# Adding the exponentials of the two key tiles on GpSimd ahead of the row sums' product

### Which function is being tuned?

```python
def layer0(x, emb, ...):
    scale, shift = jnp.split(emb @ W_emb + b_emb, 2, axis=-1)
    xn = rms_norm(x, g_norm) * (1.0 + scale) + shift
    q, k, v = ...                      # xn @ W_qkv, 16 heads of 32
    q, k = rms_norm(q, g_q), rms_norm(k, g_k)
    logits = jnp.einsum('bhqd,bhkd->bhqk', q, k) * d ** (-0.5)
    attn = jax.nn.softmax(logits, axis=-1)
    o = jnp.einsum('bhqk,bhkd->bhqd', attn, v)
    ...
    return o + o @ W_out
x = x + layer0(x, cond)
x = x + layer1(x, cond)
```

### What does the change do?

GpSimd adds the two key tiles of each head's exponentials into a tile `e_sum` (four of them, 128x256), first in its slot; the row sums' product then runs over that one tile instead of two. `weighted_v` waits for the four sums of its group ahead of both products. The tiles `e` become seven with a table of which head uses which, so that `exp` waits for the product of the group that used the tile last. The first step of `o_norm` writes over the sums in PSUM in place of a tile of its own, so the next group's product waits for the third step instead of the second. Two small tiles of layer 1 become one.

```diff
+E_BUFFER = (0, 1, 2, 3, 4, 5, 6, 0, 1, 2, 3, 4, 5, 6, 2, 3)
+E_SUM = (0, 1, H)
...
+def groups_before(h):
+    return [k for k in range(h - H, h) if E_BUFFER[k] == E_BUFFER[h]][-1] // G + 1
...
+            def key_tiles(b, h):
+                pool.wait_ge(a_e, at(b, H, h + 1))
+                wait(pool, p_o, at(b, NG, h // G))
+                tiles = e[E_BUFFER[h]]
+                g_.tensor_tensor(e_sum[h % G][:], tiles[:, 0], tiles[:, 1], ALU.add).then_inc(g_esum, 1)
+
             for s in range(FIRST, LAST):
+                for b, h in due(s, *E_SUM):
+                    key_tiles(b, h)
...
-                wait(act, p_o, at(b, NG, h // G - 1))
-                a.activation(e[h % (2 * G)][:].rearrange("p t n -> p (t n)"), ps_logit[:],
+                wait(act, p_o, at(b, NG, groups_before(h)))
+                a.activation(e[E_BUFFER[h]][:].rearrange("p t n -> p (t n)"), ps_logit[:],
...
-                v.scalar_tensor_tensor(out=o_t[:], in0=dens, scalar=-1.0, in1=o, op0=ALU.mult,
+                v.scalar_tensor_tensor(out=dens, in0=dens, scalar=-1.0, in1=o, op0=ALU.mult,
                                        op1=ALU.mult).then_inc(v_oy, 1)
...
-                v.scalar_tensor_tensor(out=o, in0=o_t[:], scalar=2.0, in1=o, op0=ALU.add,
+                v.scalar_tensor_tensor(out=o, in0=dens, scalar=2.0, in1=o, op0=ALU.add,
...
             def weighted_v(b, g):
 
-                wait(pe, v_oy, at(b, 2 * NG, 2 * g))
+                wait(pe, v_o, at(b, NG, g))
+                pe.wait_ge(g_esum, at(b, H, G * (g + 1)))
                 pe.wait_ge(a_e, at(b, H, G * (g + 1)))
                 pe.wait_ge(a_v, at(b, 2, 2))
-                for cols, weights in ((slice(0, N), None), (slice(N, 2 * N), ones_col)):
-                    for t in range(NT):
-                        for k in range(G):
-                            h = G * g + k
-                            lhsT = v_all[b % 2][:, t, h * HD:(h + 1) * HD] if weights is None else weights[:]
-                            ins = mm(ps_o[k * HD:(k + 1) * HD, cols], lhsT, e[h % (2 * G)][:, t, :],
-                                     start=(t == 0), stop=(t == NT - 1))
+                for t in range(NT):
+                    for k in range(G):
+                        h = G * g + k
+                        mm(ps_o[k * HD:(k + 1) * HD, 0:N], v_all[b % 2][:, t, h * HD:(h + 1) * HD],
+                           e[E_BUFFER[h]][:, t, :], start=(t == 0), stop=(t == NT - 1))
+                for k in range(G):
+                    ins = mm(ps_o[k * HD:(k + 1) * HD, N:2 * N], ones_col[:], e_sum[k][:], start=True, stop=True)
                 ins.then_inc(p_o, 1)
```

More of the change, by code:

```diff
@@ L21 @@
 NEG = 1e30
+E_BUFFER = (0, 1, 2, 3, 4, 5, 6, 0, 1, 2, 3, 4, 5, 6, 2, 3)
+NE = max(E_BUFFER) + 1
 FIRST, LAST = -46, (B - 1) * H + 44
@@ L150, in build @@
         heads_dram = [nc.dram_tensor(f"heads_dram{g}", [P, 4, N], F32, kind="Internal").ap() for g in range(NG)]
-        o_t = sb("o_t", [P, N])
         o_hi = sb("o_hi", [P, NG, N], F32R)
@@ L155, in build @@
         ones_col = sb("ones_col", [P, HD])
-        e = [sb(f"e{k}", [P, NT, N]) for k in range(2 * G)]
+        e = [sb(f"e{k}", [P, NT, N]) for k in range(NE)]
+        e_sum = [sb(f"e_sum{k}", [P, N]) for k in range(G)]
         head_ms = sb("head_ms", [P, 4, H])
@@ L187, in build @@
         e1 = [sb(f"e1_{q}", [P, S1]) for q in range(QT)]
-        min1 = sb("min1", [P, QT])
-        sum1 = sb("sum1", [P, QT])
+        rows1 = sb("rows1", [P, 2 * QT])
+        min1, sum1 = rows1[:, 0:QT], rows1[:, QT:2 * QT]
         e1_hi = sb("e1_hi", [P, QT, S1], F32R)
@@ L232, in build @@
         v_recip1 = sem("v_recip1")
-        g_xhi, g_xlo, g_kgain, g_nt, g_y, g_olo, g_xn, g_x, g_pad0, g_pad = map(
-            sem, ["g_xhi", "g_xlo", "g_kgain", "g_nt", "g_y", "g_olo", "g_xn", "g_x", "g_pad0", "g_pad"])
+        g_xhi, g_xlo, g_kgain, g_nt, g_y, g_olo, g_xn, g_x, g_pad0, g_pad, g_esum = map(
+            sem, ["g_xhi", "g_xlo", "g_kgain", "g_nt", "g_y", "g_olo", "g_xn", "g_x", "g_pad0", "g_pad", "g_esum"])
         block = ctx.enter_context(nc.Block())
```

### What did one profiled run look like?

The page is one execution under the profiler, slowest core; times in us unless marked ns, Lnnn a source line. Parts: engine busy times, 40 slices in busy tenths (PEclk is TensorE's granted clock), DMA queues, the critical chain, the costliest instruction groups (busy, mean ns, idle before and its releaser), DMA issues.

```text
span 540.5 us, 8857 instructions
## 1 busy us (share of the span) xinstructions
PE 451.5 (84%) x2877; PEld 320.3 (59%) x2877; DVE 308.5 (57%) x600; ACT 289.4 (54%) x646; POOL 150.4 (28%) x315
## 2 busy tenths in 40 slices
PE   5488688799988999889987998899889977976754
PEld 1266566487666776667665866677667644634431
DVE  0626258665558454865486547755685566546361
ACT  2536444476467547755675566655664555355330
POOL 2368343243423232323242323330331000100100
PEclk9689797899999899999998999999989977977955
DMA  7942823736632553345433463245324753111011
GB/s 306 262 62 88 224 59 99 244 81 165 205 70 60 156 160 116 99 125 163 144 98 85 152 175 95 65 124 180 93 53 119 224 144 90 31 56 43 1 39 39
DMA packets 39796, 64.77 MB, mean 120 GB/s; under 512 B 5172, under 2 KB 22848, under 8 KB 39752
## 3 DMA queue, kind: packets, MB, share of 16 engines
q1 hardware_dynamic: 39752, 64.22, 41.7%
HBM read 43.10 MB, written 20.97 MB: 119 GB/s over the span
## 4 chain that ended last, share of the span: by engine, by line
PE 49%; DVE 15%; issue 15%; SPq 5%; DMA 5%; POOL 5%; ACT 4%; DVEq 0%; ACTq 0%; POOLq 0%
PE ps_b L829 10%; PE ps_o L913 10%; PE ps_a L829 9%; PE ps_max L885 4%; PE ps_logit L899 3%; DVE maxima L674 3%; PE ps_d L923 3%; DMA qk_stack<-heads_dram 2%; PE ps_d L944 2%; DVE e L728 2%; DMA x_in<-in_x_dram 2%; SPq L260 2%; DVE e_lo L734 2%; DVE head_ms L654 2%; PE ps_c L938 1%
## 5 line engine op out<-in xcount | busy, mean ns | idle before, releaser
L674 DVE TENSOR_REDUCE maxima<-ps_max 128x2 f32<-128x512 f32 x128 | 88.3, 690 | 127.0 <-PE ps_max L885 126.7
L510 ACT ACTIVATE e<-ps_logit 128x512 f32<-128x512 f32 x128 | 76.1, 595 | 108.9 <-PE ps_logit L899 108.2
L405 POOL TENSOR_TENSOR o_lo<-o_n,o_hi 128x256 fp32r<-128x256 f32 x32 | 24.4, 763 | 215.1 <-ACT o_hi L524 215.1
L885 PEld LDWEIGHTS ps_max<-qk_stack 96*128 96x128 f32 x256 | 49.3, 198 | 24.3 <-issue 8.1
L885 PE MATMUL ps_max<-qk_stack 96*128 96x256 f32 x256 | 54.8, 297 | 10.7 <-DMA qk_stack<-heads_dram 10.7
L899 PE MATMUL ps_logit<-qk_stack 97*128 97x256 f32 x256 | 57.8, 309 | 5.3 <-ACT e L510 5.3
L829 PE MATMUL ps_a<-wqkv_hi,xn_hi 128*128 128x512 f32 x96 | 42.6, 443 | 7.0 <-issue 4.8
L899 PEld LDWEIGHTS ps_logit<-qk_stack 97*128 97x128 f32 x256 | 41.3, 199 | 9.8 <-ACT e L510 7.4
L944 PE MATMUL ps_d<-ident_r,e 128*128 128x128 f32 x128 | 23.5, 313 | 27.0 <-DVE e_lo L734 27.0
L829 PE MATMUL ps_b<-wqkv_hi,xn_hi 128*128 128x512 f32 x96 | 42.1, 438 | 0.0
L913 PE MATMUL ps_o<-e,v_all 128*32 128x256 f32 x512 | 40.2, 439 | 0.0
(11 more groups left out here) (139 smaller groups left out, 984.9 us busy)
## 6 DMA issues: line engine op xcount, KB each, us to landing
heads_dram<-heads_T SPq DMA_DIRECT2D x32, 512.0 KB, 4.1
qk_stack<-heads_dram SPq DMA_DIRECT2D x128, 128.0 KB, 3.9
qk_stack<-heads_dram SPq DMA_DIRECT2D x32, 256.0 KB, 3.5
x_in<-in_x_dram SPq DMA_DIRECT2D x8, 512.0 KB, 3.6
x<-in_x_dram SPq DMA_DIRECT2D x8, 512.0 KB, 3.6
out_dram<-x SPq DMA_DIRECT2D x8, 512.0 KB, 2.8
w_qkv_in<-in_L_cond_W_qkv_dram SPq DMA_DIRECT2D x4, 768.0 KB, 11.3
w_emb_in<-in_L_cond_W_emb_dram SPq DMA_DIRECT2D x4, 512.0 KB, 6.6
```

Source lines behind the costliest of these rows:

```text
L405: g_.tensor_tensor(o_lo[:, g], o_n[g % 2][:], f32(o_hi[:, g]), ALU.subtract).then_inc(g_olo, 1)
L510: a.activation(e[h % (2 * G)][:].rearrange("p t n -> p (t n)"), ps_logit[:], ACT.Exp).then_inc(a_e, 1)
L674: v.tensor_reduce(maxima[:, h // G, :, h % G], ps_max[h % 2][:].rearrange("p (t n) -> p t n", t=NT), AX.X, ALU.max).then_inc(v_max, 1)
L885: ins = mm(ps_max[h % 2][:, t * N:(t + 1) * N], q_stack[0:SHIFT_ROW, h, t * P:(t + 1) * P], k_stack[0:SHIFT_ROW, h, :], start=True, stop=True)
```

### How long did it take before?

| what | value |
|---|---|
| time, median of 3 runs | 542.73 us (542.07 to 543.51) |
| the profiled execution, time | 542.58 us |
| its span in the profile | 540.5 us |
| TensorE busy | 451.5 us, 84% |
| VectorE busy | 308.5 us, 57% |
| ScalarE busy | 289.4 us, 54% |
| GpSimd busy | 150.4 us, 28% |
| product of e and v (L913), 512 records | 40.2 us |
| product of e and ones_col (L913), 512 records | 37.5 us |

### What did the forecast say?

TensorE was taken to bound the kernel where the change acts, busy 55.12 of 60 us. The sum was 542.7 - 13 (halved product) + 10 (new waits) = 539.7, say 540 us, range 532 to 549.

### Did it help?

Run time went up by 1.0%.

The changed kernel takes 548.37 us (median of five runs, 547.36 to 552.83) against 543.51 us for the kernel before on the same chip (542.07 to 545.19): ratio 1.0101, 95% interval 1.0053 to 1.0149, slower by 1.0%. Its profiled execution took 547.36 us, with a span of 545.5 us against 540.5 before.

A forecast was written before the change was run, and what follows sets the result against it.

The forecast's parts named there:

- the halved product: Row sums' product on TensorE: half removed, 0.45 us in each of 32 groups, 14.4 us, about 13 counted as realised.
- TensorE's new wait: Ahead of a batch's first group, TensorE waits 2.0 us for head 3's sum behind the split; six batches, 12 us.
- what makes it wait is added nearly whole: Where the change acts, TensorE is the bound, so anything that makes it wait adds nearly its whole length.
- took 2 as absorbed: Of the 12 us of new waits, 2 us were taken as absorbed by idle time TensorE has anyway.
- The way to the slow side that was named: Slot 0's additions push the last Newton step, scaling and head transposes: 8 us more, no absorption, about 550 us; slower 0.32.
- GpSimd's load: 128 additions on GpSimd, about 0.76 us each, 97 us; in the mean they fit its idle time.
- The norm's first step in PSUM: First step of the output norm, written in PSUM: claimed to move no work.

### Why was the prediction wrong?

The forecast was 540 us, faster, by this sum: 13 us off for the halved product, 10 us on for TensorE's new wait behind the split of xn. The kernel became slower, 548.37 us against 543.51, 1.0%. That time lies inside the stated range of 532 to 549 us, but on the other side of the kernel before.

**The main cause.** TensorE waits about 1.95 us ahead of the first group of batches 1 to 5, because the sum of head 3 stands behind the split of xn in GpSimd's order. In the profiled execution four of those five waits are followed by a stretch at the lower of TensorE's two clock levels, 1.7 us lost in each, 6.8 us beside the 10.1 us by which the waits move the products. With nothing moved but the split, one slot later in GpSimd's order, the kernel took 533.15 us, 15.2 us less than the changed kernel and 1.8% less than the kernel before, and the waits were gone. With the waits as long as they were but TensorE kept busy in them by 1.93 us of repeated products, it took 544.33 us, 4.0 us less, and the clock behind them stayed at 1.00 where it had been 0.59.

**The halved product: right in size, not fully realised.** It was put at 0.45 us in each of 32 groups, about 13 us of it realised. The undisturbed length of a group's two products fell from 1.86 to 1.43 us, so 0.43 each, 13.8 us in all. In the middle of the program it is realised when nothing waits: over 20 groups the kernel with the later split is 9.67 us shorter than the kernel before, 8.6 of it by this term and 1.1 by less time at the low clock. Over the whole kernel the later split gains 10.2 us (543.39 to 533.15), so some 3 of the 13.8 us are not seen; where they went was not isolated.

**The new wait: right in size and place, too long in one batch of six.** Forecast was 2.0 us in six batches, 12 us. Measured were 1.94 to 1.95 us in batches 1 to 5 and 0.82 us in batch 0, 10.6 us. The split that ends at 309.83 us is followed at once by the sum (309.79 to 310.51, overlapping within what the profile resolves) and then by the product at 310.61. Next to nothing of the waits was absorbed inside the batches: in the middle of the program TensorE's other idle times, such as 1.98 us for the low part of layer 1's exponentials, are as long as before, and the terms there add up to 8.9 us against 8.49 measured.

**The step that failed: "what makes it wait is added nearly whole", which priced a wait at its length and left out what follows it.** The sum counted 12 us of waits, took 2 as absorbed, and had no term for the clock. The 2 us are not where it went wrong: the waits measured 10.6 us, near the 10 that were counted, though by a shorter wait in batch 0 and not by absorption. What was missing is the clock. Lost time, span x (1 - granted clock), has a median of 55.8 us over five runs of the changed kernel and 47.3 us over 19 of the kernel before, so 8.5 us more; what is left, span x clock, fell from 494.1 to 490.3 us. (The split is rough, since it counts half of all time at the low level as lost, also where TensorE has nothing to do.) By that second number alone the forecast of a small gain holds: 490.3 - 494.1 = -3.8 us, and -13.8 + 10.6 = -3.2 by the terms, a nearness that is in part luck, since not all of the 13.8 is realised. The clock turns it into a loss of 5. With the split moved the lost time was back at a median of 48.1 us; with the waits kept and filled by products it fell to 53.3, so 2.5 of the 8.5 us came back that way. The Trainium skill, "TensorE: Matmul & The Clock Gate", section "What's actually happening", says that the gate sets the clock by how busy TensorE has been recently; the trace agrees in four of the five waits, as in batch 4: 1.95 us idle, then 0.59 over the next 4 us, and 1.00 once the same 2 us were filled.

**The way to the slow side that was named: not what happened.** It was that the additions of a batch's first slot push GpSimd's last Newton step, and with it VectorE's scaling and the transposes of the heads, for 550 us in all. VectorE waited 1.5 us in all for that step, against 1.9 before, and the transposes of the heads show no new wait. That the 550 us came near the result is luck.

**GpSimd's load: not the cause.** 96.7 us of additions raised GpSimd's busy time from 150.4 to 241.4 us. With the split moved, all of them remain and the kernel is 1.8% faster than before. The norm's first step in PSUM, alone on the kernel before, gave a ratio of 1.0000 (0.9966 to 1.0035).

**What stays open.** Of the 8.5 us that the clock costs more, 6.0 remain with the waits filled, and no run shows what they come from. Not every idle time brings the low clock: the wait of 1.94 us that ends at 251.73 us did not, and the 1.98 us before layer 1's transposes did in three of five batches of the kernel before, in one of five of the changed kernel. Of the five low stretches in the middle of the kernel with the filled waits, one falls on that wait ahead of layer 1's transposes; four follow waits of 0.7 to 1.7 us that the kernel before has too, but without a low stretch behind them in its profile. Which idle time is answered by the low clock was not isolated, so a single wait can't be priced to better than 0 or 1.7 us; only the sum over runs can. A kernel that waits for the sums only ahead of the row sums' product, behind the product of e and v, was not run either.

### What carries over to other kernels?

When work moves to an engine with free time, look at what stands just ahead of it in that engine's order at the moment it is needed: the engine was half idle, and one step of 3.5 us in the wrong slot turned a gain of 1.8% into a loss of 1.0%. When TensorE bounds a kernel, price a new wait by its length and then read the granted clock behind waits of like length in the same trace; compare span x clock and span x (1 - clock) over several runs of two kernels to see roughly whether work or clock made the difference. Where a wait is labelled "issue", look at what ended just ahead of it: here it ended a tenth of a microsecond after GpSimd's last write, and was a wait for GpSimd.

### What did the runs show of the hardware?

After a single idle time of 1.95 us TensorE was granted its low clock in four of five cases of the profiled execution, and redundant products in that gap made the kernel 4.0 us faster than it was with the gap left idle.

In two groups that were compared, VectorE was slowed beside GpSimd where both its inputs lie in SBUF, and not where its one input lies in PSUM. Groups by line, the product of the heads with their norms (two inputs in SBUF) and the maxima (one input in PSUM), kernel after:

```profile
L693 DVE TENSOR_REDUCE maxima<-ps_max 128x2 f32<-128x512 f32 x128 | 88.3, 690 | 130.0 <-PE ps_max L904 129.7
...
L683 DVE TENSOR_TENSOR qk_raw<-qk_raw,head_y 128x512 f32<-128x512 f32 x32 | 29.8, 930 | 1.6 <-POOL head_y L411 1.5
```

The maxima took 690 ns before as well; the product went from 791 to 930 ns, 4.5 us over 32, and no longer wait of the transposes for it shows. Fifteen of the 32 products had no GpSimd instruction beside them and took 681 to 693 ns; the other 17 took 681 to 1822 ns, the longest beside GpSimd's gain multiplication, which the kernel before has too (up to 1755 ns there). The 128 maxima took 670 to 696 ns, though 73 of them had a GpSimd instruction beside them. The Trainium skill, "SBUF — State Buffer", section "Who interferes with whom", says that a VectorE instruction with two SBUF inputs contends with a GpSimd instruction that reads SBUF; these two groups agree with it.
